# Scattering whole rows into expert slots, with one contiguous load per expert on GpSimd's queue

## The chip, the cores and the metric

The kernel runs on one core of one Trainium2 chip. Its five engines run their own instruction streams and meet at semaphores: TensorE (PE, with its weight loads as PEld), VectorE (DVE), ScalarE (ACT), GpSimd (POOL) and SyncE (SP). SP, ACT and POOL can issue DMAs, and all of these run on the core's 16 DMA engines. The metric is the device time of one execution in microseconds (us).

## What is computed

Two pre-norm layers on 8 sequences of 256 tokens with 256 features, all in float32:

```
x = x + linear_attention_0(layernorm(x))    # 16 heads of 16
x = x + moe(layernorm(x))                   # 64 experts, top 8, capacity 512
x = x + linear_attention_1(layernorm(x))    # 16 heads of 128, gated
x = x + gated_mlp(layernorm(x))             # 1024 hidden
```

The second line is the one that changes. A token's 8 best experts are chosen from its softmax. Each (token, expert) pair gets a slot, the pair's rank among the tokens of that expert, and a pair whose rank is 512 or more is dropped. Each expert runs its gated MLP (96 hidden) over its 512 slots, and a token adds up its 8 result rows, weighted by its probabilities. Of 64 x 512 = 32,768 slots, at most 16,384 hold a token.

## The kernel before

There are three stages, one after the other.

**Layer 0** goes by sequence, in turns b = 0 to 7 and a last one that finishes. In turn b the scores of sequence b, the output and second layernorm of b - 1 and the slots of b - 2 are worked on together. PE and ACT run turns 2 to 6 as a loop (`Fori(2, LASTB)`), DVE and POOL turns 3 to 5. The other turns are written out.

In one turn POOL does three things in order. It takes the reciprocal square root for the second layernorm (`rsqrt(... "a_var2" ...)`, line 447). When DVE has written the slot numbers of b - 2 (`a_slots3`, line 1482), it runs `a_scatter` (line 439): 16 indirect DMAs, one for each of 2 tiles of 128 tokens and 8 choices, each writing 128 token numbers of 4 bytes into the table `slot_ids` in HBM. Then it takes the reciprocal square root for the first layernorm of a later sequence. DVE's `a_norm2` (line 1308) waits for the first of these and writes the normalized rows `xh2`, which SP stores into `xhat_rows` in HBM (line 357). The table is first filled by two DMAs of SP with a number that no token has (line 353).

**Experts**: after all scatters have landed, SP loads the table into SBUF (line 370). For each expert, `gather` on POOL copies its 512 token numbers (line 492) and issues four indirect DMAs (line 497), each of which fetches 128 rows of 1 KB from `xhat_rows` into `xg`, two experts deep. A slot without a token is out of bounds and fetches nothing; `xg` is cleared once for that. PE transposes the expert's rows (`b_trans`, line 742), multiplies them with the gate and up weights in three passes (`b_hidden`, line 754) and with the down weights (`b_out`, line 767), in the order `b_trans(e+1)`, `b_hidden(e)`, `b_out(e-1)`. ACT and DVE split rows, weights and hidden values into a high and a low part. SP loads each expert's weights (288 KB), stores its 512 result rows into `y_rows` in HBM (line 384, 512 KB) and loads a piece of layer 1's weights (416 KB) with every second expert.

```
def b_trans(e, s):
    pe.wait_ge(b_rows[s], (e - s) * 32 + 64)
```

`gather(e, s)` for a later expert waits until the transposes of expert e - 2 are done.

**Layer 1**: POOL gathers each token's 8 rows from `y_rows` (line 532), DVE adds them up, and attention and MLP follow in loops over the sequences.

Of the kernel before, what the change touches and what calls it, by code (L numbers as in the profile page):

```python
# [10 lines left out]
I32 = mybir.dt.int32  # L11
U32 = mybir.dt.uint32
# [4 lines left out]
P = 128  # L17
NB, SEQ, D = 8, 256, 256
T = NB * SEQ
# [21 lines left out]
EXPERT_WORDS = 2 * (DC * 2 * FE + D) + (E + 2) * CT + 4 * CT * D + 2 * CAP  # L41
# [3 lines left out]
DROPPED = 65536.0  # L45

# [53 lines left out]
def build(nc, x, consts, ids, w0, b0qk, b0v, w0out, b0out, slopes0, gatew, moe_in, moe_down,  # L100
          slopes1, w1, norm1, identity, out,
          xhat_rows, slot_ids, y_rows):
    with ExitStack() as ctx:
# [12 lines left out]
        tokens = sb("tokens", [P, T // P], I32)  # L116
# [90 lines left out]
        xh2 = take([TB, D])  # L207
# [15 lines left out]
        scat = [take([TB * TOPK], I32) for _ in range(2)]  # L223
        tok = [take([TB], I32) for _ in range(2)]
        no_id = take([CAP * E // P // 2])
# [6 lines left out]
        all_ids = take([E, CT], I32)  # L232
        idx = [take([CT], I32) for _ in range(2)]
# [31 lines left out]
        x_first x_loaded ident_loaded consts_loaded small_loaded w0_loaded w0o_loaded norm_loaded table_filled no_id_ready xg_cleared nslope_ready decay0_exp  # L265
# [4 lines left out]
        a_sel_steps a_ntop a_exp a_selb a_rank_ps a_pos_steps a_slot_steps a_scat a_tok a_ids a_stored a_x1sum  # L270
        b_first_ids b_all_ids b_idx b_x_ps b_xhi b_xlo b_whi b_wlo b_dhi b_dlo
# [11 lines left out]
        b_stored = [sem(f"b_stored{i}") for i in range(2)]  # L283
        d_row = [sem(f"d_row{i}") for i in range(TB * TOPK)]
# [42 lines left out]
        NSMALL = 6  # L327

        B2 = 2
        FIRST_IDS = 4  # L330
        LASTB = NB - 1

# [4 lines left out]
        def _(sp):  # L337
# [11 lines left out]
            sp.wait_ge(S["no_id_ready"], 1)  # L349
            n = no_id.shape[1]  # L350
            tab = slot_ids.rearrange("(a p n) o -> a p (n o)", a=E * CAP // (P * n), p=P)
            for a in range(tab.shape[0]):
                sp.dma_start(tab[a], no_id.bitcast(I32)).then_inc(S["table_filled"], 16)

            def store_xhat(b):
                sp.wait_ge(S["a_xh2"], b + 1)
                sp.dma_start(xhat_rows[bass.ds(b * SEQ, SEQ), :].rearrange("(t p) d -> p t d", p=P),
                             xh2).then_inc(S["a_stored"], 16)

            with sp.Fori(0, NB) as b:  # L360
                store_xhat(b)


            sp.wait_ge(S["a_scat"], NB)
            sp.wait_ge(S["decay1_ready"], 4)
            sp.wait_ge(S["a_stored"], 16 * NB)

            def load_ids(first, last, loaded):

                sp.dma_start(all_ids[:, first:last, :], slot_ids[first * CAP:last * CAP, :].rearrange(  # L370
                    "(e p c) o -> p e (c o)", p=P, c=CT)).then_inc(S[loaded], 16)
# [15 lines left out]
            def expert_step(e, s, more_weights=True):  # L387

                if more_weights:
                    load_expert(e + 2, s)  # L390
                store_expert(e - 1, 1 - s)
# [19 lines left out]
            expert_step(E - 2, 0, more_weights=False)  # L411
            load_layer1(E // B2 - 1)
            expert_step(E - 1, 1, more_weights=False)
# [12 lines left out]
        def own(b):  # L426
            return 1 if isinstance(b, int) and b == LASTB else 0

        def a_scatter(pool, b, pairs=range(TB * TOPK)):

            if pairs[0] == 0:
                if not own(b):
                    after(pool, "a_ids", b * (16 * TB * TOPK))
                pool.wait_ge(S["a_scat"], b + 1)
                pool.tensor_copy(tok[own(b)], tokens[:, bass.ds(b * TB, TB)]).then_inc(S["a_tok"], 1)
                pool.wait_ge(S["a_tok"], b + 1)
# [13 lines left out]
        def _(pool):  # L450
            pool.memset(one[:], 1.0)
            pool.memset(half[:], -0.5).then_inc(S["half_ready"], 1)
            pool.memset(no_id, 1.0).then_inc(S["no_id_ready"], 1)
# [30 lines left out]
            pool.wait_ge(S["a_stored"], 16 * NB)  # L484
# [1369 lines left out]
```

## Time and profile before

| | |
|---|---|
| median of 3 runs | 1613.29 us (1609.67 to 1613.32) |
| span of the profiled execution | 1678.1 us, 29622 instructions |
| PE busy | 1406.9 us, 84% of the span |
| DVE busy | 1048.8 us, 62% |
| ACT busy | 907.2 us, 54% |
| POOL busy | 708.6 us, 42% |
| HBM read, written | 86.97 MB, 37.95 MB |

The page gives one profiled execution: its own time is shown as the span from the first to the last instruction. Medians are of executions without a profile. Layer 0 takes the first 390 us of the span, the experts the next 450 us, layer 1 the rest. A busy share is an average over these three stages.

### The profile page before, as it was taken

The numbers are of one execution on the slowest core, as the hardware profiler recorded it, in microseconds if no ns is written. First come the engines' busy times: TensorE is split into PE (matmuls) and PEld (weight loads), VectorE is DVE, ScalarE is ACT, GpSimd is POOL, SyncE is SP. The second block draws the span as 40 slices with busy tenths as digits, with TensorE's granted clock in tenths as the row PEclk, the third lists the DMA queues.
The fourth block names the chain that finished last, engine by engine and source line by source line (L and its number), as shares of the span: only waits on it lengthen the run. The fifth ranks groups of instructions, "written<-read, shape, count | busy, mean of one in ns | idle before, by whom it ended". The sixth has DMA issues, their size and how long they took to land.

```text
span 1678.1 us, 29622 instructions
## 1 busy us (share of the span) xinstructions
PE 1406.9 (84%) x9056; PEld 1255.2 (75%) x9056; DVE 1048.8 (62%) x2172; ACT 907.2 (54%) x1767; POOL 708.6 (42%) x761
## 2 busy tenths in 40 slices
PE   5988877612787888888829999999999999999997
PEld 4776666511676666766619999998999999899996
DVE  5555555551566566665547677676767767677665
ACT  6554444311455555555416666666666666666663
POOL 2034444455766666666355234152523415242010
PEclk9998888755999999999959999999999999999998
DMA  2000000012556566566521010010101001010000
GB/s 99 7 8 7 7 6 6 7 21 36 186 188 199 183 196 207 188 200 189 186 73 38 2 35 23 15 44 13 41 3 31 25 13 44 13 38 7 7 1 7
DMA packets 67671, 108.95 MB, mean 65 GB/s; under 512 B 27205, under 2 KB 46469, under 8 KB 67488
## 3 DMA queue, kind: packets, MB, share of 16 engines
q1 hardware_dynamic: 44224, 74.24, 13.6%
q0 software_dynamic: 22528, 33.72, 7.4%
q8 instruction: 30, 0.49, 0.1%
q10 hardware_dynamic: 864, 0.29, 0.1%
q14 instruction: 25, 0.20, 0.1%
HBM read 86.97 MB, written 37.95 MB: 74 GB/s over the span
## 4 chain that ended last, share of the span: by engine, by line
PE 56%; issue 18%; POOL 12%; DVE 5%; DMA 4%; ACT 3%; POOLq 1%; another core or an unknown queue 1%; DVEq 0%; ACTq 0%; SPq 0%
PE bank L834 15%; PE bank L839 7%; POOL experts L497 7%; PE bank L884 6%; PE bank L823 5%; POOL slot_ids L439 4%; PE bank L869 3%; PE bank L859 3%; DMA experts<-xhat_rows,experts 3%; PE bank L754 3%; PE bank L925 3%; PE bank L742 2%; ACT layer_r L1034 2%; PE bank L870 2%; PE bank L860 2%
## 5 line engine op out<-in xcount | busy, mean ns | idle before, releaser
L834 PE MATMUL bank<-layer_r 128*128 128x256 f32 x2048 | 309.7, 289 | 11.1 <-issue 5.1
L497 POOL DMA_INDIRECT experts<-xhat_rows,experts x256 | 268.4, 1048 | 119.8 <-issue 88.0
L1328 DVE TENSOR_TENSOR layer_r<-W,layer_r 128x1024 fp32r<-128x1024 f32 (+2 forms) x229 | 256.4, 1121 | 58.3 <-ACT layer_r L1166 57.7
L834 PEld LDWEIGHTS bank<-layer_r 128*128 128x128 f32 x2048 | 267.8, 192 | 16.1 <-issue 13.0
L559 POOL TENSOR_TENSOR layer<-layer 128x256 f32<-128x256 f32 x120 | 87.3, 728 | 422.5 <-ACT layer L1241 422.1
L1166 ACT ACTIVATE layer_r<-W 128x1024 fp32r<-128x1024 f32 (+2 forms) x226 | 221.8, 982 | 56.9 <-PE bank L884 36.3
L754 PE MATMUL bank<-experts_r 128*96 128x512 f32 x768 | 210.7, 427 | 0.0
L532 POOL DMA_INDIRECT layer<-y_rows,layer x128 | 170.4, 1331 | 38.2 <-issue 29.4
L742 PE MATMUL bank<-ident,experts 128*128 128x128 f32 x512 | 78.0, 302 | 124.3 <-DMA experts<-xhat_rows,experts 113.8
L839 PE MATMUL bank<-layer_r 128*128 128x256 f32 x1024 | 175.7, 284 | 0.0
L754 PEld LDWEIGHTS bank<-experts_r 128*96 128x96 f32 x768 | 132.2, 177 | 51.3 <-issue 1.4
L742 PEld LDWEIGHTS bank<-ident,experts 128*128 128x128 f32 x512 | 63.3, 154 | 132.5 <-issue 124.4
L439 POOL DMA_INDIRECT slot_ids<-W x128 | 128.1, 1001 | 49.1 <-issue 42.8
L839 PEld LDWEIGHTS bank<-layer_r 128*128 128x128 f32 x1024 | 146.0, 192 | 0.0
L1565 DVE TENSOR_TENSOR experts_r<-bank,experts_r 128x512 fp32r<-128x512 f32 x128 | 82.4, 685 | 92.5 <-ACT experts_r L1107 56.9
L1107 ACT ACTIVATE experts_r<-bank 128x512 fp32r<-128x512 f32 x128 | 69.4, 594 | 109.0 <-PE bank L742 62.7
L447 POOL TENSOR_TENSOR rstd<-var,half 128x2 f32<-128x2 f32 x40 | 30.4, 761 | 218.7 <-DVE var L1300 200.7
L1224 ACT ACTIVATE layer<-bank 128x512 f32<-128x512 f32 x128 | 76.5, 598 | 79.3 <-PE bank L839 74.7
L1034 ACT ACTIVATE layer_r<-W 32x256 fp32r<-32x256 f32 x256 | 115.6, 497 | 2.4
L884 PE MATMUL bank<-layer_r 128*128 128x256 f32 x672 | 106.9, 294 | 0.0
L767 PEld LDWEIGHTS bank<-experts_r 96*128 96x128 f32 x768 | 100.3, 189 | 8.3 <-DVE experts_r L1589 1.1
L767 PE MATMUL bank<-experts_r 96*128 96x256 f32 x768 | 101.9, 282 | 0.9 <-DVE experts_r L1589 0.9
(140 smaller groups left out, 2680.5 us busy)
## 6 DMA issues: line engine op xcount, KB each, us to landing
y_rows<-experts SPq DMA_DIRECT2D x64, 512.0 KB
W<-in_w SPq DMA_DIRECT2D x32, 416.0 KB
experts<-in_moe_in SPq DMA_DIRECT2D x64, 192.0 KB
experts<-in_moe_down SPq DMA_DIRECT2D x64, 96.0 KB
experts<-xhat_rows,experts POOLq DMA_INDIRECT x256
xhat_rows<-W SPq DMA_DIRECT2D x8, 256.0 KB
slot_ids<-W POOLq DMA_INDIRECT x128
layer<-y_rows,layer POOLq DMA_INDIRECT x128, 3.6
```

The source lines that it names most:

```text
L439: pool.indirect_dma_start(slot_ids, bass.IndirectOffsetOnAxis(ap=scat[own(b)][:, c:c + 1].bitcast(U32), axis=0), tok[own(b)][:, c // TOPK: ...
L497: pool.indirect_dma_start(xg[s][:, c, :], None, xhat_rows, bass.IndirectOffsetOnAxis(ap=idx[s][:, c:c + 1].bitcast(U32), axis=0), bounds_c ...
L532: pool.indirect_dma_start(rows[:, at, :], None, y_rows, bass.IndirectOffsetOnAxis(ap=sidx[:, c:c + 1].bitcast(U32), axis=0), bounds_check= ...
L742: ins = pe.transpose(bank[c][:, t * P:(t + 1) * P], xg[s][:, t, c * P:(c + 1) * P], ident[:])
L754: ins = pe.matmul(bank[2 + 2 * s + w][0:FE, :], W[s][:, at:at + FE], x_[s][:, c, :], start=(n == 0), stop=(n == 3 * DC - 1))
L767: ins = pe.matmul(bank[6 + n][:, t * D:(t + 1) * D], h[s][0:FE, q * P:(q + 1) * P], W[s][0:FE, WE:], start=(k == 0), stop=(k == 2))
L834: pe.matmul(out, Whi1[s][:, c * step + at:c * step + at + P], x_[:, c, :], start=(n == 0 and c == 0 and x_ is hi), stop=False, skip_group_ ...
L839: ins = pe.matmul(out, Wlo1[s][:, c * step + at:c * step + at + P], hi[:, c, :], start=False, stop=(c == DC - 1), skip_group_check=True)
L884: ins = pe.matmul(bank[7][:, t * D:(t + 1) * D], g[h % 2][:, t * P:(t + 1) * P], W[h % 2][:, HW:] if W else out_weights(h), start=(h == 0 ...
L1034: ins = nc.scalar.activation(dst[r, h, :], src[r, m, :], ACT.Identity, scale=parity[r, odd:odd + 1])
L1166: nc.scalar.activation(Whi1[i % 2][:, 0:W.shape[1]], W, ACT.Copy).then_inc(S["d_whi"], 1)
L1328: return nc.vector.tensor_tensor(dst, src, hi.bitcast(F32), ALU.subtract)
```

## The change

1. `slot_ids`, `tokens`, `tok`, the table's filling, its loading and `xhat_rows` with its stores are gone.
2. `a_scatter` writes the rows themselves: each of its 16 indirect DMAs for a sequence writes 128 rows of 1 KB from `xh2` into the pair's slot of `y_rows`. `xh2` and the slot numbers are four sequences deep, each with a semaphore `a_sent`.
3. `y_rows` must hold finite numbers in unused slots, so it is cleared first: POOL sets `D1` to zero, SP writes it out 16 times (`ROW_FILLS` = 64 * 512 * 256 / (128 * 16 * 256) = 16; 2 MB each, 33.55 MB in all), and POOL waits for all of it ahead of turn 2.
4. In the expert stage POOL issues one plain DMA of 512 KB per expert, with 4 KB in one piece for each partition, in place of the copy and the four gathers. It still waits for the transposes of expert e - 2.
5. The loops of layer 0 are written out on PE, ACT, DVE and POOL, since the buffer of a sequence is `b % 4`.
6. The first expert weights are loaded once the last scores are masked; ACT and DVE no longer wait for the scatters.

```diff
+            sp.wait_ge(S["zeros_ready"], 1)
+            n = H1 * SEQ // D
+            rows_of = y_rows.rearrange("(a p n) d -> a p (n d)", p=P, n=n)
+            for a in range(ROW_FILLS):
+                sp.dma_start(rows_of[a], D1[:].rearrange("p a b -> p (a b)")).then_inc(S["rows_cleared"], 16)
+
+            sp.wait_ge(S["a_prob"], NB * 3 * NG)
...
             for s in range(2):
                 load_expert(s, s)
-            sp.wait_ge(S["a_ids"], 16 * NB * TB * TOPK)
-            load_ids(0, FIRST_IDS, "b_first_ids")
-            load_ids(FIRST_IDS, E, "b_all_ids")
+            all_sent(sp)
             load_expert(2, 0)
...
             for c in pairs:
                 pool.indirect_dma_start(
-                    slot_ids, bass.IndirectOffsetOnAxis(ap=scat[own(b)][:, c:c + 1].bitcast(U32), axis=0),
-                    tok[own(b)][:, c // TOPK:c // TOPK + 1], None, bounds_check=E * CAP - 1, oob_is_err=False,
-                ).then_inc(S["a_ids"], 16)
+                    y_rows, bass.IndirectOffsetOnAxis(ap=scat[b % SENDS][:, c:c + 1].bitcast(U32), axis=0),
+                    xh2[b % SENDS][:, c // TOPK, :], None, bounds_check=E * CAP - 1, oob_is_err=False,
+                ).then_inc(a_sent[b % SENDS], 16)
...
-            pool.memset(no_id, 1.0).then_inc(S["no_id_ready"], 1)
+            pool.memset(D1[:], 0.0).then_inc(S["zeros_ready"], 1)
...
             turn(1, True, True, False)
-            pool.wait_ge(S["small_loaded"], 16 * NSMALL)
-            pool.wait_ge(S["table_filled"], 16 * (E * CAP // (P * no_id.shape[1])))
-            turn(2, True, True, True)
-            with pool.Fori(3, LASTB - 1) as b:
+            pool.wait_ge(S["rows_cleared"], 16 * ROW_FILLS)
+            for b in range(2, LASTB - 1):
                 turn(b, True, True, True)
...
-            def gather(e, s):
+            all_sent(pool)
+
+            def load_rows(e, s):
                 if not isinstance(e, int) or e >= B2:
                     pool.wait_ge(S["b_x_ps"], e - 1)
-                    pool.wait_ge(b_rows[s], (e - s) * 32)
+                    pool.wait_ge(b_rows[s], (e - s) * 8)
                     pool.sem_inc(S["pool_carrier"], 1)
-                pool.tensor_copy(idx[s], all_ids[:, bass.ds(e, 1), :].rearrange("p a b -> p (a b)")
-                                 ).then_inc(S["b_idx"], 1)
-                pool.wait_ge(S["b_idx"], e + 1)
-                pool.sem_inc(S["pool_carrier"], 1)
-                for c in range(CT):
-                    pool.indirect_dma_start(
-                        xg[s][:, c, :], None, xhat_rows,
-                        bass.IndirectOffsetOnAxis(ap=idx[s][:, c:c + 1].bitcast(U32), axis=0),
-                        bounds_check=T - 1, oob_is_err=False).then_inc(b_rows[s], 16)
+                pool.dma_start(xg[s], y_rows[bass.ds(e * CAP, CAP), :].rearrange("(p c) d -> p c d", c=CT)
+                               ).then_inc(b_rows[s], 16)
...
-            with pe.Fori(2, LASTB) as b:
+            for b in range(2, LASTB):
                 turn(b, True, True, True)
...
-                           (("a_x2T_ps", b), ("a_stored", 16 * b)), "a_xh2")
+                if b >= SENDS:
+                    dve.wait_ge(a_sent[b % SENDS], SENT * (b // SENDS))
+                scale_rows(lambda t: x1[:, t, :], xh2[b % SENDS], mv2, rstd2, b, "a_rstd2", (), "a_xh2")
```

## Rows read from the trace of the kernel before

**Rows 1.** Busy us (count) of PE, PEld, DVE, ACT, POOL; clock, DMA share, GB/s.

```profile
420.00:845.00 425.00, 350.37 (x2010) 285.51 (x2008) 255.61 (x444) 218.40 (x440) 270.74 (x306) 0.93 0.60 191
...
872.00:1678.00 806.00, 783.67 (x5692) 744.31 (x5692) 560.18 (x1120) 512.13 (x927) 255.42 (x260) 0.99 0.07 21
```

**Rows 2.** Timeline of POOL over one expert: start us, us, engine, line, operation.

```profile
441.90 0.19 POOL L492 COPY experts<-experts 128x4 int32 x1 [0.18 <-issue]
442.96 1.02 POOL L497 DMA_INDIRECT experts<-xhat_rows,experts  x1 [0.87 <-issue]
...
448.31 0.18 POOL L492 COPY experts<-experts 128x4 int32 x1
```

**Rows 3.** Timeline of PE over one expert whose rows were there in time.

```profile
439.86 1.04 PE L742 MATMUL bank<-ident,experts 128*128 128x128 f32 x8
440.65 3.02 PE L754 MATMUL bank<-experts_r 128*96 128x512 f32 x12
...
444.95 1.04 PE L742 MATMUL bank<-ident,experts 128*128 128x128 f32 x8
```

**Rows 4.** Waits between 420 and 835 us: total us, times, longest us.

```profile
PEld bank L742 <- issue: 70.0, 33, 4.0
PE bank L742 <- DMA experts<-xhat_rows,experts: 55.3, 28, 3.8
```

**Rows 5.** The tile y_rows: issue ns min/median/max, first and last start us.

```profile
L384 SPq DMA_DIRECT2D y_rows<-experts x64: 14/305/697, 425.2 to 837.9; - x64
```

**Rows 6.** Timeline where the expert stage begins: POOL and PE.

```profile
399.62 1.08 POOL L497 DMA_INDIRECT experts<-xhat_rows,experts  x1 [0.92 <-POOL experts L492]
...
403.62 1.00 POOL L497 DMA_INDIRECT experts<-xhat_rows,experts  x1 [0.30 <-issue]
...
406.69 1.94 PE L742 MATMUL bank<-ident,experts 128*128 128x128 f32 x8 [54.29 <-DMA experts<-xhat_rows,experts]
...
418.35 1.10 PE L742 MATMUL bank<-ident,experts 128*128 128x128 f32 x8 [0.49 <-DMA experts<-xhat_rows,experts]
```

**Rows 7.** Chain that ended last, at the end of layer 0.

```profile
390.23 4.54 DMA slot_ids<-W
394.79 3.50 DMA experts<-slot_ids
```

**Rows 8.** DMA rates, 837 to 843 us in 40 slices, where two stores run.

```profile
GB/s 437 355 410 382 437 437 410 55 0 0 0 137 355 410 382 437 437 410 410 410 110 0 0 0 0 0 0 0 0 0 0 0 55 0 0 0 55 0 0 0
```

**Rows 9.** DMA rates, 0 to 30 us in 40 slices.

```profile
GB/s 0 0 130 219 121 63 135 369 436 399 392 348 230 12 35 0 210 153 248 401 440 382 440 259 88 0 0 0 0 0 0 0 0 0 0 0 0 0 0 0
```

**Rows 10.** Timeline of POOL in turn 2.

```profile
96.84 0.92 POOL L447 TENSOR_TENSOR rstd<-var,half 128x2 f32<-128x2 f32 x1 [7.65 <-DVE var L1300]
105.13 0.18 POOL L435 COPY W<-tokens 128x2 int32<-128x2 int32 x1 [7.37 <-DVE W L1482]
106.35 1.19 POOL L439 DMA_INDIRECT slot_ids<-W  x1 [1.04 <-issue]
...
125.80 0.97 POOL L439 DMA_INDIRECT slot_ids<-W  x1 [0.30 <-issue]
```

**Rows 11.** PE's turns 1, 2 and 3, columns as in Rows 1.

```profile
59.50:88.60 29.10, 27.25 (x167) 23.92 (x166) 18.56 (x57) 19.20 (x44) 1.80 (x3) 1.00 0.03 10
88.60:123.40 34.80, 29.06 (x168) 24.59 (x166) 21.89 (x60) 19.21 (x44) 14.78 (x17) 0.98 0.04 9
123.40:169.00 45.60, 34.61 (x164) 27.42 (x164) 23.76 (x68) 19.20 (x44) 20.80 (x22) 0.84 0.03 6
```

**Rows 12.** All DMA queues, 184 to 226 us: packets, MB, share of 16 engines.

```profile
q1 hardware_dynamic: 272, 0.26, 1.7%
q0 software_dynamic: 512, 0.01, 0.9%
```

**Rows 13.** Gathers of the expert stage: duration ns min/median/max.

```profile
L497 POOL DMA_INDIRECT experts<-xhat_rows,experts x256: 994/1002/1484, 399.6 to 818.3; - x128
```

**Rows 14.** Scatters of layer 0: busy us, mean ns, idle before.

```profile
L439 POOL DMA_INDIRECT slot_ids<-W x128 | 128.1, 1001 | 49.1 <-issue 42.8
```

More of the change, by code:

```diff
@@ L45 @@
 DROPPED = 65536.0
+SENDS = 4
+ROW_FILLS = E * CAP * D // (P * H1 * SEQ)
 CONSTS = {}
@@ L206, in build @@
         x1 = take([TB, D])
-        xh2 = take([TB, D])
+        xh2 = [take([TB, D]) for _ in range(SENDS)]
         x2T = take([DC, SEQ])
@@ L221, in build @@
         wsum = take([TB * TOPK])
-        scat = [take([TB * TOPK], I32) for _ in range(2)]
-        tok = [take([TB], I32) for _ in range(2)]
-        no_id = take([CAP * E // P // 2])
+        scat = [take([TB * TOPK], I32) for _ in range(SENDS)]
         take, take_r = stage(("experts", EXPERT_WORDS, F32), ("experts_r", EXPERT_R_WORDS, F32R))
@@ L231, in build @@
         Whi, Wlo = ([take_r([WE + D], F32R) for _ in range(2)] for _ in range(2))
-        all_ids = take([E, CT], I32)
-        idx = [take([CT], I32) for _ in range(2)]
         xg = [take([CT, D]) for _ in range(2)]
@@ L283, in build @@
         b_stored = [sem(f"b_stored{i}") for i in range(2)]
+        a_sent = [sem(f"a_sent{i}") for i in range(SENDS)]
         d_row = [sem(f"d_row{i}") for i in range(TB * TOPK)]
@@ L325, in after, with all_sent @@
                 eng.wait_ge(S[name], value)
-        NSMALL = 6
+        NSMALL = 5
         B2 = 2
-        FIRST_IDS = 4
         LASTB = NB - 1
+        SENT = 16 * TB * TOPK
+        def all_sent(eng):
+            for i in range(SENDS):
+                eng.wait_ge(a_sent[i], SENT * (NB // SENDS))
         block = ctx.enter_context(nc.Block())
@@ L346, in _ @@
             sp.dma_start(X[:, TB:, :], x[:, TB:, :]).then_inc(S["x_loaded"], 16)
[L349 to L371, printed above, removed]
+            sp.wait_ge(S["zeros_ready"], 1)
[4 more added lines that the diff above has]
+            sp.wait_ge(S["a_prob"], NB * 3 * NG)
             def load_expert(e, s):
@@ L385, in store_expert, with expert_step @@
                              yo[s]).then_inc(b_stored[s], 16)
-            def expert_step(e, s, more_weights=True):
-                if more_weights:
+            def expert_step(e, s, more=True):
+                if more:
                     load_expert(e + 2, s)
@@ L410, in _ @@
             load_layer1(E // B2 - 2)
-            expert_step(E - 2, 0, more_weights=False)
+            expert_step(E - 2, 0, more=False)
             load_layer1(E // B2 - 1)
-            expert_step(E - 1, 1, more_weights=False)
+            expert_step(E - 1, 1, more=False)
             store_expert(E - 1, 1)
@@ L666, in a_back2 @@
                 after(pe, "a_xlo", b + 3 if not isinstance(b, int) or b < LASTB - 1 else NB)
-                transpose4(bank[0], xh2).then_inc(S["a_x2T_ps"], 1)
+                transpose4(bank[0], xh2[b % SENDS]).then_inc(S["a_x2T_ps"], 1)
             def a_logits(b):
@@ L1092, in _ @@
             turn(1, True, True, True)
-            with act.Fori(2, LASTB) as b:
+            for b in range(2, LASTB):
                 turn(b, True, True, True)
@@ L1479, in a_slots3 @@
                 dve.wait_ge(S["a_slot_steps"], (b + 1) * SLOT_STEPS)
-                if not own(b):
-                    after(dve, "a_ids", b * (16 * TB * TOPK))
-                nc.vector.tensor_copy(scat[own(b)], wsum).then_inc(S["a_scat"], 1)
+                nc.vector.tensor_copy(scat[b % SENDS], wsum).then_inc(S["a_scat"], 1)
             def turn(b, stats, front, ahead, back, back2):
@@ L1549, in _ @@
             turn(2, True, True, True, True, True)
-            with dve.Fori(3, LASTB - 1) as b:
+            for b in range(3, LASTB - 1):
                 turn(b, True, True, True, True, True)
@@ L1607, in b_pair @@
                     b_down(e + 1, 1 - s)
-            for s in range(2):
-                ins = nc.vector.memset(xg[s], 0.0)
-            ins.then_inc(S["xg_cleared"], 1)
             for e in range(2):
```

36 lines of the change are left out of this document (10 added, 26 removed).

## The prediction

> **What bounds the kernel now.** I read the busy time by stretch first, since the page's shares mix three stages. Layer 1 is PE's: 783.67 us busy of 806 at clock 0.99, with the DMA engines 7% busy. The change does not touch it [rows 1]. In the expert stage no engine is full: PE is busy 350.37 us of 425, POOL 270.74, the DMA engines 60% [rows 1]. So what sets its pace is read from one expert. Results of expert 0 and expert 63 are stored at 425.2 and 837.9 us, which is (837.9 - 425.2) / 63 = 6.55 us per expert [rows 5]. POOL's timeline shows the same period: its copies of two experts stand 448.31 - 441.90 = 6.41 us apart, with four gathers and no long pause between [rows 2]. PE needs less. Where rows were there in time, its transposes follow each other after 444.95 - 439.86 = 5.09 us, without a gap [rows 3]. The list of waits agrees: before the transposes PE and its weight loads idled 55.3 + 70.0 us, the first put down to the gathers' landing [rows 4]. POOL's issue of four gathers is the bound of this stage, with their landing behind it.
>
> In layer 0 a turn of PE takes 29.1 us without a scatter (turn 1), 34.8 and 45.6 with one (turns 2 and 3), and turns 4 to 6 repeat the last at 41.4 to 43.6 [rows 11]. POOL is nearly full too: from its reciprocal root to the slot numbers 105.13 - 96.84 = 8.3 us, to the first scatter 1.2, to the end of the 16th 125.80 + 0.97 - 106.35 = 20.4, and another root of 0.9: 30.8 us [rows 10].
>
> The profiled span is 1678.1 us, the median 1613.3, so 64.8 us are in the profiled execution alone or nearly so. I look for them in those turns: what they have above POOL's 30.8 is 4.0 + 14.8 + 12.8 + 10.6 + 10.9 = 53 us. The expert stage's pace is POOL's own chain of issues, so I carry its gain from the span to the median unchanged.
>
> **The expert stage.** Per expert, one copy and four gathers go and one plain DMA comes. No row shows a plain DMA from POOL. Below, it costs what one gather's issue costs (median 1.00 us [rows 13], with its gap 1.3); above, what four cost, (448.31 - 442.96) = 5.35 us [rows 2]. I take 1.3, as it has 128 pieces like one gather. Even 5.35 would only just show, for then PE is next: its 5.09 us at full clock [rows 3]. Its mean busy time is 350.37 / 62.8 experts (2010 matmuls, 32 each) = 5.58 us, which contains stretches at a lower clock (mean 0.93) [rows 1]. Those are the two ends. I take 5.3, because PE without pauses will hold its clock more often than it does now. The gain is 63 x (6.55 - 5.3) = 79 us, ends 92 and 61.
>
> Can the DMA engines carry it? Per expert they move 512 KB of rows (now about half of that, since empty slots fetch nothing), 512 KB of results, 288 KB of weights and 208 KB of layer 1's: 1.56 MB. At 191 GB/s they are 60% busy [rows 1], so full they would move 318 GB/s and need 4.9 us. That hides under 5.3, with little to spare. The load of expert e still waits for the transposes of e - 2, two periods less one transpose ahead of its use, about 9 us; issue and landing together need 1.3 + 3.1 (below), so it is hidden, and costs the excess if the queues double that.
>
> **The way in.** Now the last scatter ends at 390.23 + 0.97 = 391.2 us, the table is read from 394.79 on [rows 7], and PE's first transposes start at 406.69 [rows 6]: 15.5 us. After the change: 3.6 for the scatters' landing, as now (394.79 - 391.2); 1.3 to issue the load; its landing, 2.07 as for the gather (403.62 + 1.00 to 406.69 [rows 6]) and 1.0 for 384 KB more at 400 GB/s. That is 8.0: a gain of 7.5, or 3.5 if the issue costs as much as four gathers. Then the transposes of expert 2 come 418.35 - 406.69 = 11.7 us after those of expert 0 [rows 6], behind two experts' gathers. With loads at hand PE's own work there is 2 x 1.94 + 3.5 to 3.9, so a gain of 4 (0 to 4).
>
> **The fill.** 33.55 MB go out behind the load of x, which ends near slice 25 of 40, 18.7 us [rows 9]. Two stores of results running alone move 355 to 437 GB/s [rows 8]. At 400 the fill takes 84 us, and with 1 us to land it ends at 103.7. POOL wants to start its root of turn 2 at 96.84 [rows 10]; DVE's `a_norm2` waits for it, and everything in DVE's and PE's order behind that. So 7 us are lost once; 0 at 437 GB/s, 17 at 355. The Trainium skill ("DMA: Bandwidth & Descriptors", Bandwidth, on where 436 GB/s comes from) lets HBM bind a transfer between HBM and SBUF at about 358 GB/s; by that, an estimate, 94 us and a loss of 17. The trace does not agree for these short stores: eleven of their fifteen full slices stand at 410 or 437 [rows 8].
>
> **The scatters.** Still 16 issues in each of 8 sequences. A scatter of 4-byte elements takes 1.00 us [rows 14], a gather of 1 KB rows 1.00 [rows 13]; so nothing in the sum. The copy of token numbers goes (1.2 us from it to the first scatter, of which the wait's part stays); at 0.03 us more per issue 4 us would come. I put 0, with 5 us either way. Four buffers of `xh2` keep DVE from waiting: the scatter of b - 4 was issued a turn and a half earlier. Dropped stores of `xhat_rows`, the cleared `xg` and the earlier weights are hidden under turns and under the way in, and cost or give nothing.
>
> **Sum.** -79 - 4 - 7.5 + 7 + 0 = -83.5 us: against the profiled execution 1678.1 - 83.5 = 1594.6, against the median 1530. From the ends of the terms: -92 - 4 - 7.5 + 0 - 5 = -108.5 to -61 - 0 - 3.5 + 17 + 5 = -42.5, so 1505 to 1571.
>
> **Rivals.**
> *Written-out turns give time too.* If the 53 us in layer 0's turns are paid without a profile and go with the loops or with the 4-byte writes, the time is 1530 - 53 = 1477. For it: turns 3 to 6 come by a jump back, turn 1 does not [rows 11]. Against it: the median has no room for much of them, and between 184 and 226 us no queue of instruction fetches appears at all [rows 12]. The Trainium skill ("Runtime: NRT & Kernel Launch", Instruction fetch mechanics) says that a jump to a page that is not held forces a fetch before execution goes on. By that rule fetches should stand in that stretch; the trace has none there. Chance 0.12.
> *The fill is slow.* The other side: if stores of 16 KB pieces alone only make half of 400 GB/s, the fill ends at 18.7 + 168 + 1 = 188 and turn 2 loses 91 us, which gives 1530 - 7 + 91 = 1614. The kernel is slower than before once that loss passes 90.5 us, below about 200 GB/s. Against it: every inner slice of the two stores [rows 8]. Chance 0.06.
> *The DMA engines take PE's place.* Row loads of 512 KB collide with stores of 512 KB, and the period stays at 6.1: the gain of the stage is 28 us and the time 1581. For it: 4.9 against 5.09. Against it: 4 KB pieces now stand where 1 KB rows are collected. Chance 0.11.
> *The change does not do what it says.* A plain DMA of POOL costs it the 6.4 us that four gathers and a copy cost. Then only the way in remains, against the fill: about 1609. Chance 0.05. The Trainium skill ("DMA: Bandwidth & Descriptors", SWDGE vs HWDGE vs iDMA) would give a plain transfer to SP or ACT, since GpSimd writes descriptors in software into SBUF and VectorE can lock it out. The gathers go the same way and reach 1.48 us at most against a median of 1.00 [rows 13].
>
> **Numbers.** The forecast (1505 to 1571, likeliest 1530) has the remaining 0.66. A measurement of this kernel tells about 0.3%, 4.8 us, from no change. Faster: 0.66 + 0.12 + 0.11 and 0.01 of the fourth, 0.90. The rest of the fourth and about half of the second end within 0.3%, 0.06; slower keeps 0.04, nearly all of it the second. The range 1484 to 1582 takes in the forecast, half of the first rival and nearly all of the third.
>
> **What would show it.** Right: about 5.3 us between stores of results and PE 95% busy between 420 us and the stage's end; one POOL DMA of about 1 us per expert; a wait of POOL for the fill near 100 us, under 20 us long; first transposes about 8 us after the last scatter. Wrong: stores 6 us apart with the DMA share near 0.9; a POOL that is busy throughout the expert stage; PE idle for tens of us in turn 2; turns of 30 us in the profile with the median falling by as much as the span.

## The result, and the profile after

The changed kernel takes 1506.33 us (median; 1503.9 to 1507.21) against 1611.48 us (1609.24 to 1613.32) for the kernel before. The ratio is 0.935, 95% interval 0.9335 to 0.9364. The forecast was 1530 and the range 1484 to 1582: the sign and the main place, the expert stage, were right, and 24 us more came than forecast. The time lies close to the low end of the forecast's 1505 to 1571.

The page of the changed kernel: the span, and busy time, share and instructions of each engine.

```profile
span 1505.4 us, 28723 instructions
PE 1350.4 (90%) x9056; PEld 1222.2 (81%) x9056; DVE 1043.4 (69%) x2170; ACT 901.5 (60%) x1767; POOL 462.6 (31%) x497
```

Now the span lies 0.9 us below the median; before, it lay 65 us above it. So the spans of the two profiles must not be subtracted: 1678.1 - 1505.4 = 172.7 us, of which the medians show 105.2. The profiled execution of the changed kernel is one of the four in its median (1507.21 us); that of the kernel before was a slow one, as its span lies 4% above those of the 27 executions of this kernel that ran beside the experiments (1602.7 to 1613.8 us). The first experiment below gives a profile near the median, of the same work in another form.

The tile y_rows: issue ns (min/median/max), first and last start us. These rows answer [rows 5, 13, 14].

```profile
L418 POOL DMA_INDIRECT y_rows<-W x128: 972/973/1965, 107.8 to 317.9; - x128
L469 POOL DMA_DIRECT2D experts<-y_rows x64: 537/537/598, 321.0 to 644.2; - x64
L372 SPq DMA_DIRECT2D y_rows<-experts x64: 337/356/365, 342.9 to 666.2; - x64
```

Results are stored every (666.2 - 342.9) / 63 = 5.13 us, where it was 6.55 [rows 5]. A plain load costs POOL 0.54 us per expert instead of four gathers of 1.00. A scatter of 1 KB rows costs POOL by the median what one of 4-byte words cost, 0.97 (the means are 1.01 and 1.00 [rows 14]).

A window inside the expert stage, columns as in [rows 1], and its longest waits (total us, times, longest us):

```profile
350.00:640.00 290.00, 286.09 (x1789) 238.04 (x1788) 220.35 (x389) 186.93 (x391) 30.11 (x56) 1.00 0.90 299
```

```profile
POOL experts L469 <- PE bank L708: 260.6, 56, 5.8
...
ACT experts_r L1076 <- DMA experts<-in_moe_in: 41.2, 34, 2.6
...
PE bank L720 <- DVE experts_r L1531: 3.6, 8, 1.0
```

PE is busy 286.09 of 290 us at clock 1.00, POOL 30. POOL now waits for PE, not PE for POOL [rows 4]. What is left of PE's pauses hangs on ACT's wait for the expert weights. The DMA share went from 0.60 [rows 1] to 0.90.

POOL's timeline at turn 2 and at the end of layer 0, then PE's first transposes. They answer [rows 10] and [rows 6].

```profile
99.70 0.69 POOL L426 TENSOR_TENSOR rstd<-var,half 128x2 f32<-128x2 f32 x1 [11.97 <-DMA y_rows<-D]
107.80 1.19 POOL L418 DMA_INDIRECT y_rows<-W  x1 [7.41 <-issue]
...
317.89 0.97 POOL L418 DMA_INDIRECT y_rows<-W  x1 [0.30 <-issue]
320.97 1.16 POOL L469 DMA_DIRECT2D experts<-y_rows  x2 [2.10 <-DMA y_rows<-W]
```

```profile
326.00 1.94 PE L708 MATMUL bank<-ident,experts 128*128 128x128 f32 x8 [40.15 <-DMA experts<-y_rows]
```

The fill holds POOL until 99.70 us. The first transposes come 326.00 - 317.89 = 8.1 us after the last scatter's issue; before it was 16.5 [rows 6, 7]. PE had stood idle for 40.15 us by then: at the end of layer 0 POOL's scatters set the time alone.

### The profile page after: what moved, and what is told of

It reads as the page before. It is cut to its first block, busy times and chain, and to the rows that moved or that the text cites. A ratio compares the mean times of both kernels' runs of the same rounds, so it can differ in the third digit from the quotient of the medians.

```text
span 1505.4 us, 28723 instructions
## 1 busy us (share of the span) xinstructions
PE 1350.4 (90%) x9056; PEld 1222.2 (81%) x9056; DVE 1043.4 (69%) x2170; ACT 901.5 (60%) x1767; POOL 462.6 (31%) x497
## 4 chain that ended last, share of the span: by engine, by line
PE 61%; DMA 10%; DVE 9%; ACT 8%; issue 6%; POOL 2%; SPq 2%; another core or an unknown queue 0%; DVEq 0%; POOLq 0%; ACTq 0%
PE bank L800 17%; DMA experts<-in_moe_in 9%; PE bank L805 8%; PE bank L850 6%; PE bank L789 6%; ACT layer_r L999 4%; PE bank L835 4%; PE bank L825 4%; PE bank L891 3%; PE bank L826 2%; PE bank L836 2%; PE bank L622 2%; POOL y_rows L418 2%; PE bank L601 1%; DVE experts L1543 1%
## 5 line engine op out<-in xcount | busy, mean ns | idle before, releaser
L720 PE MATMUL bank<-experts_r 128*96 128x512 f32 x768 | 194.2, 402 | 4.3 <-DVE experts_r L1531 3.9
L720 PEld LDWEIGHTS bank<-experts_r 128*96 128x96 f32 x768 | 121.1, 163 | 52.7 <-issue 6.7
L418 POOL DMA_INDIRECT y_rows<-W x128 | 129.4, 1011 | 79.2 <-issue 44.1
L469 POOL DMA_DIRECT2D experts<-y_rows x64 | 34.5, 539 | 291.4 <-PE bank L708 289.3
L708 PE MATMUL bank<-ident,experts 128*128 128x128 f32 x512 | 68.2, 277 | 42.3 <-DMA experts<-y_rows 40.2
L789 PE MATMUL bank<-layer_r 128*128 128x512 f32 x384 | 97.4, 404 | 1.5 <-DVE layer_r L1292 1.5
L708 PEld LDWEIGHTS bank<-ident,experts 128*128 128x128 f32 x512 | 58.3, 143 | 42.9 <-issue 42.8
L1653 DVE TENSOR_TENSOR layer<-bank,D 128x256 f32<-128x256 f32 x128 | 54.2, 424 | 54.0 <-PE bank L826 54.0
```

Of the source, the lines that this page charges most:

```text
L418: pool.indirect_dma_start(y_rows, bass.IndirectOffsetOnAxis(ap=scat[b % SENDS][:, c:c + 1].bitcast(U32), axis=0), xh2[b % SENDS][:, c // T ...
L708: ins = pe.transpose(bank[c][:, t * P:(t + 1) * P], xg[s][:, t, c * P:(c + 1) * P], ident[:])
L720: ins = pe.matmul(bank[2 + 2 * s + w][0:FE, :], W[s][:, at:at + FE], x_[s][:, c, :], start=(n == 0), stop=(n == 3 * DC - 1))
L789: ins = pe.matmul(bank[1 + n % 6][:, :], x_[:, c, t * P:(t + 1) * P], W[s][:, c * 512:(c + 1) * 512], start=(k == 0), stop=(k == 3 * DC - 1))
```

## The experiments

The experiments ran in three rounds on three chips (e1 to e4; e8 to e11; e6, e7, e12 and e13), each round with the kernel before beside it. Its medians were 1610.02, 1606.80 and 1609.95 us there and 1611.48 with the result. Where two runs of different rounds lie less than 5 us apart, the reading therefore rests on their traces and not on the medians.

### Layer 0: what the loops, the scatters and the ring of buffers do

**e1_loops_written_out**: the kernel before with its layer-0 loops written out, as the change does, and nothing else.

```
-            with pe.Fori(2, LASTB) as b:
-                turn(b, True, True, True)
+            for b in range(2, LASTB):
+                turn(b, True, True, True)
```
(and the same on ACT, DVE and POOL)

> The kernel before, with the loops of layer 0 on PE, ACT, DVE and POOL written out and nothing else changed. Theory (the 65 us by which the profiled span exceeded the median are paid under the profile alone and come with the scatters of 4-byte elements): median 1611 us within 4, span again 1670 to 1685, turns 3 to 6 again 41 to 46 us. Rival (the jumps back cost it): turns near 30 us and a span near 1615; if they are paid without a profile too, a median of 1555 to 1575.

Measured: 1610.33 us, ratio 1.0002 (0.9986 to 1.0018), with a span of 1606.8 us in the profile. The forecast was right that the 65 us are not in the median. They do not come with the 4-byte writes, which this kernel still makes: its span is 71.3 us shorter. The rival's signs came, turns near 30 us (from block 0 to block 4 the scatters start 30.7 us apart) and a shorter span, but no lower median. That the jumps back, or the loops at all, make a profile longer is not shown: each of the two profiles is of one execution, and the other executions of the looped kernel have spans of at most 1613.8 us. The forecast was not right on the place either: from first to last scatter 55.9 of the 71.3 went, but the period of the expert stage, whose loops are the same in both, fell as well, from 6.55 [rows 5] to 6.36 us:

```profile
L384 SPq DMA_DIRECT2D y_rows<-experts x64: 337/362/363, 366.3 to 766.9; - x64
```

(766.9 - 366.3) / 63 = 6.36. Why the expert stage was 12 us longer in that one execution is open; no run was made for it. This kernel's profile stands within 4 us of its median, so it is the one against which the change is taken apart below.

POOL's timeline in this kernel (the first scatter of all, the first of blocks 4, 6 and 7, the one after POOL's long pause, and the last), PE's first transposes, and the first scatters of blocks 4, 6 and 7 of the changed kernel:

```profile
103.73 1.19 POOL L439 DMA_INDIRECT slot_ids<-W  x1 [1.04 <-issue]
...
226.43 1.04 POOL L439 DMA_INDIRECT slot_ids<-W  x1 [0.89 <-POOL W L435]
...
284.31 1.04 POOL L439 DMA_INDIRECT slot_ids<-W  x1 [0.88 <-POOL W L435]
...
308.02 0.98 POOL L439 DMA_INDIRECT slot_ids<-W  x1 [0.88 <-POOL W L435]
313.86 0.98 POOL L439 DMA_INDIRECT slot_ids<-W  x1 [4.86 <-issue]
...
331.74 0.97 POOL L439 DMA_INDIRECT slot_ids<-W  x1 [0.30 <-issue]
```

```profile
347.44 1.94 PE L742 MATMUL bank<-ident,experts 128*128 128x128 f32 x8 [52.72 <-DMA experts<-xhat_rows,experts]
```

```profile
229.03 1.04 POOL L418 DMA_INDIRECT y_rows<-W  x1 [8.19 <-DVE W L1445]
...
275.55 1.00 POOL L418 DMA_INDIRECT y_rows<-W  x1 [2.07 <-DVE W L1445]
...
298.73 0.97 POOL L418 DMA_INDIRECT y_rows<-W  x1 [0.31 <-issue]
```

From the first scatter of block 4 to the last of block 7 it is 331.74 - 226.43 = 105.3 us here and 317.89 - 229.03 = 88.9 after the change. The forecast has no term for these 16.4 us. DVE's timeline of the written-out kernel gives a first lead: it may not write the slot numbers of a block before the scatters of the block before have landed. In blocks 0 to 4 it waits for no landing; in blocks 5 and 6 it does:

```profile
251.65 0.17 DVE L1482 CAST W<-W 128x16 int32<-128x16 f32 x1 [6.01 <-DMA slot_ids<-W]
...
282.94 0.17 DVE L1482 CAST W<-W 128x16 int32<-128x16 f32 x1 [5.68 <-DMA slot_ids<-W]
```

**e10_slot_numbers_one_deep**: the changed kernel with that wait put back.

```
                 dve.wait_ge(S["a_slot_steps"], (b + 1) * SLOT_STEPS)
+                if 0 < b < LASTB:
+                    dve.wait_ge(a_sent[(b - 1) % SENDS], SENT * ((b - 1) // SENDS + 1))
```

> The changed kernel with one wait added: DVE writes the slot numbers of a block only when the scatters of the block before are done, as before the change (the last block excepted, as there). Theory: the four-deep ring of slot numbers is what lets POOL issue the last four blocks back to back (88.9 us from the first scatter of block 4 to the last of block 7, against 105.3 us in the kernel before with its loops written out), and 11 to 16 us come back: 1516 to 1523 us. Rival: those 16 us came with the tok copies that POOL no longer makes and with its pause of 4.9 us that waits for nothing visible: 1504 to 1509 us.

Measured: 1511.23 us (1508.65 to 1512.93), 4.9 above the changed kernel and in neither range.

```profile
229.23 1.04 POOL L418 DMA_INDIRECT y_rows<-W  x1 [8.19 <-DVE W L1447]
321.73 0.97 POOL L418 DMA_INDIRECT y_rows<-W  x1 [0.30 <-issue]
```

Blocks 4 to 7 take 92.5 us, 3.6 more than in the changed kernel, and DVE waits 3.11 and 1.85 us for the landing in blocks 5 and 6. So the ring alone explains a fifth of the 16.4 us. The next two runs were made for the rest.

**e7_small_scatters** and **e12_small_scatters_one_deep**: scatters of one 4-byte word instead of a row, in the changed kernel and in e10.

```
-                    y_rows, bass.IndirectOffsetOnAxis(...),
-                    xh2[b % SENDS][:, c // TOPK, :], None, ...
+                    slot_ids, bass.IndirectOffsetOnAxis(...),
+                    xh2[b % SENDS][:, c // TOPK, 0:1].bitcast(I32), None, ...
```

> The changed kernel with scatters that write one 4-byte word per slot into the table of slot numbers' buffer instead of the 1 KB row; the rows are left out (the experts work on zeros), all else stays, the fill and the waits too. Theory (rows travel no slower than 4-byte words; in the written-out kernel before a 4-byte scatter landed 4.5 us after its issue, against 2.4 us for rows): PE's first transposes come 10 us after the last scatter's issue instead of 8.1, and the time is 1507 to 1510 us. Rival (rows cost time in the turns or at the landing): 1490 to 1503 us.

> Both edits, 4-byte scatters as in e7_small_scatters (the rows left out) and slot numbers written only when the scatters of the block before have landed, as in e10_slot_numbers_one_deep (1511.2 us; its blocks 4 to 7 took POOL 92.5 us). Theory (the late landing of 4-byte scatters, times the wait for it in each block, is where the kernel before lost the rest of its last four blocks): 95 to 99 us for blocks 4 to 7 and 1515 to 1521 us. Rival (the landing does not differ, and the rest went into the tok copies and their waits on POOL): 92 to 93 us and 1510 to 1513 us.

Measured: e7 1506.26 us (1505.12 to 1508.74), no different from the changed kernel, just below the theory's 1507 to 1510; e12 1521.58 us (1521.27 to 1523.64), just above the theory's range and far from the rival's. The chains that ended last show the landing of the last scatter, from issue, at the end of layer 0: the changed kernel first, then e7.

```profile
317.89 2.43 DMA y_rows<-W
```

```profile
316.65 4.57 DMA slot_ids<-W
```

A 4-byte scatter lands 4.57 us after its issue (4.50 in the written-out kernel before), a scatter of 1 KB rows 2.43; the medians of all 128 are 4.6 and 2.4. The words also go into another buffer than the rows, the table of slot numbers, and no run tells the size of the element from the place it goes to. In the changed kernel nobody waits for the landing but at the very end. There e7 takes 325.91 - 316.65 = 9.3 us to the first transposes instead of 8.1, and blocks 4 to 7 are 1.3 us shorter, so the time is the same. With slot numbers one deep DVE waits for the landing in blocks 5 and 6 (5.41 and 7.11 us); POOL's timeline of e12:

```profile
229.65 1.04 POOL L418 DMA_INDIRECT slot_ids<-W  x1 [8.18 <-DVE W L1447]
...
287.95 1.02 POOL L418 DMA_INDIRECT slot_ids<-W  x1 [9.11 <-DVE W L1447]
...
330.30 0.97 POOL L418 DMA_INDIRECT slot_ids<-W  x1 [0.30 <-issue]
```

Blocks 4 to 7 take 100.7 us. Set side by side: small landing late alone 87.6, one deep alone 92.5, both 100.7, the written-out kernel before 105.3. So 11.8 of the 16.4 us are the wait for a landing together with a landing that is 2 us later, and either the ring or the rows take most of it away. The last 4.6 us were not separated. The kernel before still has a copy of token numbers with 1.1 us to the first scatter in each block, and the pause of 4.86 us above. That pause is 4.6 us longer than the usual 0.30, as large as the whole rest, and it begins while SP's loads of the first experts' weights are under way. Their issue in the written-out kernel before:

```profile
306.02 0.35 SPq L376 DMA_DIRECT2D experts<-in_moe_in  x1
...
307.36 0.43 SPq L378 DMA_DIRECT2D experts<-in_moe_down  x1
```

Their last packet starts at 311.20 us in the trace. In the changed kernel the same loads go out earlier, at 265.01 us, and POOL does not pause. So point 6 of the change may hold this part. What keeps POOL waiting is not shown, and no run was made for it.

**e6_fill_doubled**: how fast is the fill, and is there slack behind it?

```
-ROW_FILLS = E * CAP * D // (P * H1 * SEQ)
+ROW_FILLS = 2 * E * CAP * D // (P * H1 * SEQ)
...
-    args.append(nc.dram_tensor("y_rows", (E * CAP, D), F32, kind="Internal").ap())
+    args.append(nc.dram_tensor("y_rows", (2 * E * CAP, D), F32, kind="Internal").ap())
```

> The changed kernel with a rows buffer of twice the size and 32 fills of 2 MB instead of 16, so 67 MB are zeroed ahead of the scatters. Theory (the fill runs at the 427 GB/s that its end showed, and past the moment at which POOL wants it every microsecond goes straight into the time): the fill ends at 99.7 + 33.55 MB / 427 GB/s = 178 us, POOL's root of turn 2 waits some 80 us for it, and the time is 1506 + 78 = 1580 to 1588 us. Rival: later turns and the back-to-back scatters of the last blocks make part of the delay up: 1535 to 1575 us.

Measured: 1583.81 us (1582.71 to 1584.97), 77.5 above the changed kernel, as the theory said. POOL's root of turn 2 starts at 177.54 instead of 99.70 us, 77.8 later for 33.55 MB: 431 GB/s. Nothing of it is made up later.

```profile
177.54 0.69 POOL L426 TENSOR_TENSOR rstd<-var,half 128x2 f32<-128x2 f32 x1 [88.24 <-DMA y_rows<-D]
```

### The expert stage: what sets 5.13 us, and what the loads' form and queue cost

**e2_four_gathers**: the changed kernel with four gathers of rows per expert in place of the load.

```
-                pool.dma_start(xg[s], y_rows[bass.ds(e * CAP, CAP), :]...)
+                pool.tensor_scalar(idx[s], idx[s], float(B2 * CAP), None, ALU.add).then_inc(S["b_idx"], 1)
+                pool.wait_ge(S["b_idx"], e + 1)
...
+                for c in range(CT):
+                    pool.indirect_dma_start(xg[s][:, c, :], None, y_rows, ...idx[s][:, c:c + 1]...)
```

> The kernel after, but each expert's 512 rows are fetched from their slots by four indirect DMAs of POOL, with an index operation ahead of them, as before the change. Theory (POOL's chain of issues was the bound of the expert stage): stores of results 6.4 to 6.6 us apart, a median of 1587 to 1597 us. Rival (the contiguous rows, or anything else about the data's layout, gave the gain): stores 5.1 to 5.6 us apart, a median of 1506 to 1537.

Measured: 1594.44 us (1590.68 to 1596.63), ratio 0.9908 (0.9885 to 0.9932). The issue of the stores:

```profile
L374 SPq DMA_DIRECT2D y_rows<-experts x64: 337/356/366, 349.1 to 749.9; - x64
```

(749.9 - 349.1) / 63 = 6.36 us per expert, the period of the written-out kernel before to the digit and just under the theory's 6.4. POOL's waits from 350 to 640 us:

```profile
POOL experts L475 <- issue: 39.4, 123, 2.2
POOL experts L475 <- POOL experts L471: 39.3, 45, 0.9
POOL experts L471 <- PE bank L722: 5.4, 8, 1.2
```

What it waits for is its own issue and its own index operation, and hardly PE. POOL's issue of four gathers was the bound of the stage, and 88 of the 105 us come from taking it out.

**e3_four_loads** and **e13_four_loads_from_sp**: the load cut into four of 32 partitions, on POOL's and on SP's queue.

```
-                pool.dma_start(xg[s], y_rows[bass.ds(e * CAP, CAP), :].rearrange(...))
+                for c in range(CT):
+                    r = P // CT
+                    pool.dma_start(xg[s][c * r:(c + 1) * r], y_rows[bass.ds(e * CAP + c * P, P), :].rearrange(...))
```

> The kernel after, with the load of 512 KB cut into four plain loads of 128 KB, all from POOL: four times the issues. Theory (POOL has 4.5 us of 5.1 idle per expert, and a plain load costs it 0.54 us plus a gap): 2.5 to 3.5 us of issues per expert stay hidden, median 1506 us within 4. Rival (each DMA of POOL costs what a gather does, or smaller loads land late): stores 5.4 to 6.4 us apart, a median of 1523 to 1586.

> The row loads on SP's queue as in e4_loads_from_sp (1496.2 us, 5.02 us per expert, TensorE busy throughout), each cut into four loads of 32 partitions as in e3_four_loads (1525.9 us, 5.41 us per expert). Theory A (each load is more packets for the DMA engines whoever issues it: 4 more loads' worth of short ones took the DMA time of an expert from 4.57 to 4.98 us in e3): DMA share 0.96 or more and 5.15 to 5.4 us per expert, 1505 to 1520 us. Theory B (the pieces cost on POOL's queue alone): 5.02 to 5.05 us per expert, 1494 to 1499 us.

Measured: e3 1525.89 us (1524.0 to 1530.35); e13 1520.59 us (1518.01 to 1522.21). The theory of e3 (no difference) fell: 20 us went, though POOL was busy for only 103.82 of 290 us; the rival's 5.4 us came. The windows of e3, of e13 and of e4 (below; one load on SP's queue), columns as in [rows 1]:

```profile
350.00:640.00 290.00, 273.55 (x1695) 225.95 (x1694) 210.76 (x372) 177.87 (x371) 103.82 (x212) 1.00 0.93 284
```

```profile
350.00:640.00 290.00, 274.49 (x1698) 226.43 (x1697) 212.66 (x372) 181.25 (x372) 0.00 (x0) 1.00 0.98 284
```

```profile
350.00:640.00 290.00, 289.65 (x1826) 242.99 (x1825) 227.61 (x400) 195.73 (x399) 0.00 (x0) 1.00 0.91 306
```

Both move fewer bytes per us than the changed kernel (284 against 299 GB/s) at a higher DMA share. On SP's queue it is the same as on POOL's, 5.37 us per expert (5.41 in e3), so theory A of e13 holds in its numbers (the time is 0.6 us above its 1520): cutting the load costs DMA time, whoever issues it. Time of 16 engines per expert is share by period: 0.91 x 5.02 = 4.6 us in e4, 0.98 x 5.37 = 5.3 in e13. The reason that theory A gave does not hold: by the packets in the two traces, the short ones (4 bytes, 71 per expert in e4, 117 in e13) take only 0.06 us more, while the packets of 4 KB, 250 per expert in both, take 229 ns each instead of 187, which is 0.6 us. Why they are slower is open. A piece is both a quarter of the load and confined to 32 of the 128 partitions, and no run tells the two apart.

**e11_weights_pieces_later**: less DMA work in the stage.

```
             with sp.Fori(0, E // B2 - 2) as i:
                 expert_step(i * 2 + 1, 1)
-                load_layer1(i)
                 expert_step(i * 2 + 2, 0)
...
             store_expert(E - 1, 1)
+            for i in range(W1_PIECES):
+                load_layer1(i)
```

> The changed kernel with the 32 pieces of layer 1's weights (416 KB each, one per two experts) loaded after the last expert instead of between the experts, so that each expert moves 208 KB less. Theory (in the changed kernel the DMA engines set 5.13 us per expert, by landing the expert weights late): 5.02 us per expert, that is the stores' first and last issue 316 us apart, and ACT's waits for the expert weights fall by more than half. Rival (POOL's issue of the row loads sets it): 5.1 us per expert and the waits stay. The whole time says little, since layer 1 then waits for 13 MB, some 35 to 45 us.

Measured: 1533.71 us in all, with the load of 13 MB uncovered. In the stage:

```profile
L372 SPq DMA_DIRECT2D y_rows<-experts x64: 332/356/366, 343.3 to 658.9; - x64
```

```profile
350.00:640.00 290.00, 290.00 (x1832) 243.62 (x1831) 228.47 (x401) 200.09 (x399) 30.66 (x57) 1.00 0.81 265
```

```profile
ACT experts_r L1075 <- DMA experts<-in_moe_in: 15.5, 47, 0.6
```

5.01 us per expert, PE never idle, ACT's wait for the weights 15.5 us instead of 41.2. So PE's own need is 5.01, and what the changed kernel has above it, 0.12 us per expert, is the weights landing too late. The trace of the changed kernel says at which experts: about nine tenths of ACT's wait (37.0 us) stand at weights that SP sends right behind a piece of layer 1's weights. e11 takes away that order together with the bytes, so it does not tell which of the two makes the weights late.

**e4_loads_from_sp** and **e9_loads_from_act**: the same load on another queue. On SP it stands behind the weights' loads and ahead of the store; on ACT behind the copy of the transposed rows.

```
             def expert_step(e, s, more=True, rows=False):
                 if more:
                     load_expert(e + 2, s)
+                if rows:
+                    load_rows(e + 3, 1 - s)
                 store_expert(e - 1, 1 - s)
```
```
                     b_copy(e + 1, 1 - s)
+                    if rows:
+                        load_rows(e + 3, 1 - s)
                     b_gate_up(e + 1, 1 - s)
```

> The kernel after, with the loads of rows issued from SP, each right after the weights' loads and ahead of the wait for a result. Theory (which queue issues the load doesn't matter while it goes out soon after the transposes that free the buffer): median 1506 us within 5, stores 5.1 to 5.2 us apart. Rival (SP's order holds the loads, the weights and the stores up, so a queue of its own is worth something): stores 5.4 to 6.0 us apart, a median of 1523 to 1560.

> The row loads are issued by ACT, behind its copy of the transposed rows, so they have a queue of their own that is not SP's and not POOL's. Theory A (what costs the changed kernel 0.11 us per expert against loads on SP's queue is POOL's kind of queue): 5.02 us per expert, 1494 to 1499 us. Theory B (it is that a second queue runs beside SP's, so that weights, stores and rows land later than when one queue sends them in order): 5.1 us per expert, 1503 to 1509 us. Above 1510 us the issue in ACT's own order would cost.

Measured: e4 1496.18 us (1495.26 to 1496.62), ratio 0.9293 (0.9272 to 0.9314), below both of its expectations; e9 1505.73 us (1503.68 to 1506.72), theory B. The stores of e4, then of e9:

```profile
L372 SPq DMA_DIRECT2D y_rows<-experts x64: 337/355/366, 338.5 to 654.7; - x64
```

```profile
L372 SPq DMA_DIRECT2D y_rows<-experts x64: 337/356/366, 341.0 to 664.7; - x64
```

5.02 us per expert on SP's queue, 5.14 on ACT's, 5.13 on POOL's. The median landing of the transfers from 350 to 640 us, by tile (KB each, us), for e4 and e9 with ACT's wait for the weights: the changed kernel, e4, e9.

```profile
experts<-y_rows POOLq DMA_DIRECT2D x56, 512.0 KB, 4.5
...
experts<-in_moe_in SPq DMA_DIRECT2D x55, 192.0 KB, 4.9
```

```profile
experts<-y_rows SPq DMA_DIRECT2D x57, 512.0 KB, 4.5
...
experts<-in_moe_in SPq DMA_DIRECT2D x58, 192.0 KB, 4.7
```

```profile
ACT experts_r L1074 <- DMA experts<-in_moe_in: 16.9, 27, 1.8
```

```profile
experts<-y_rows ACTq DMA_DIRECT2D x56, 512.0 KB, 4.0
...
experts<-in_moe_in SPq DMA_DIRECT2D x55, 192.0 KB, 5.0
```

```profile
ACT experts_r L1061 <- DMA experts<-in_moe_in: 39.0, 29, 2.2
```

With one queue, which sends the weights before the rows, ACT waits 16.9 us for the weights; with a second queue, POOL's or ACT's, it waits 41.2 or 39.0. These medians of the landing mix two kinds of loads, and in e4 and e9 the trace has the landing of only half of them. Counted like for like, for the weights sent right behind a piece of layer 1's, the medians are 4.97 us in the changed kernel, 4.68 in e4 and 5.01 in e9. So it is that the rows have a queue of their own, and not POOL's kind of queue, that costs 0.11 us per expert: 63 x 0.11 = 7 of the 10 us. Another 1.9 lie in the way in: from the last scatter's issue to the first transposes 6.2 us in e4 and 6.6 in e9, against 8.1. That part does go with POOL's queue.

**e8_sp_and_late_wait**: e4, with POOL's wait for the fill behind the root of turn 2.

```
+                if b == 2:
+                    pool.wait_ge(S["rows_cleared"], 16 * ROW_FILLS)
                 if scatter:
                     a_scatter(pool, b - 2)
...
-            pool.wait_ge(S["rows_cleared"], 16 * ROW_FILLS)
             for b in range(2, LASTB - 1):
```

> The row loads on SP's queue, as in e4_loads_from_sp (1496.2 us), and POOL's wait for the fill moved from the head of turn 2 to just ahead of that turn's first scatter, so that the second-layernorm root of turn 2 no longer waits for the fill. If the fill's 4.4 us in layer 0 are paid because that root is late, the first scatter starts some 4 us earlier and the time is 1490 to 1494 us. Rival: the scatter itself would wait for the fill, or the turns make the delay up, since POOL issues back to back in the last four blocks: 1495 to 1498 us.

Measured: 1492.68 us (1491.54 to 1493.12), ratio 0.927 (0.9235 to 0.9305), inside the theory's range. POOL's timeline:

```profile
94.25 1.01 POOL L439 TENSOR_TENSOR rstd<-var,half 128x2 f32<-128x2 f32 x1 [7.55 <-DVE var L1263]
103.62 1.19 POOL L431 DMA_INDIRECT y_rows<-W  x1 [8.35 <-issue]
```

The root no longer waits for the fill, and the first scatter comes at 103.62, as early as in the written-out kernel before (103.73) and 4.2 us earlier than in the changed kernel. Against e4, from another round, the gain of 3.5 us in the median is no more than what the kernel before differs between these rounds (3.2); it rests on the traces, in which the first scatter comes 2.1 us earlier than in e4 and the last one 3.4. It is the fastest version here, 13.7 us below the changed kernel by the medians and 13 by the ratios to the kernel before (0.927 against 0.935).

## Why the forecast came out 24 us too high

Each term against what the change did from the written-out kernel before (span 1606.8) to the changed kernel (1505.4):

| Term | Forecast us | Measured us | From |
|---|---|---|---|
| Fill, to the first scatter | +7 | +4.1 | 107.80 - 103.73 |
| Blocks 0 to 3 | 0 | -1.5 | 121.2 against 122.7 |
| Blocks 4 to 7 | 0 (5 either way, all scatters) | -16.4 | 88.9 against 105.3 |
| Way in | -7.5 | -7.6 | 8.1 against 15.7 |
| First experts | -4 | -2.0 | 16.9 against 18.9 |
| 63 periods | -79 | -77.3 | 5.13 against 6.36 |
| Layer 1 | 0 | -0.7 | 839.2 against 839.9 |
| Sum | -83.5 | -101.4 | |

The remaining 3.8 us between -101.4 and the medians' -105.2 is how the two spans stand to their medians. Another 1.8 of the 24 us are the median of the kernel before, 1611.5 where the forecast subtracted from 1613.3.

**The step that failed** is the one on the scatters: "Four buffers of `xh2` keep DVE from waiting", and so nothing in the sum. The issue costs were right (0.97 us each, rows or words), but the step looked at what the four buffers must not cost, not at what the single buffer of slot numbers had cost. In the kernel before, DVE waits in blocks 5 and 6 for the landing of the block before (6.01 and 5.68 us in the rows above). Up to block 4 POOL itself waits some 7 us for the slot numbers, and the landing is over by then; when the work ahead runs out, POOL's scatters set the time alone and every wait adds. e10, e7 and e12 show 11.8 of the 16.4 us as this wait; the cause of the other 4.6 stays open, with POOL's pause beside the weights' loads as the likeliest. It was to be seen beforehand: PE's 54 us of idle time before the first transposes [rows 6] say that POOL's last scatters are the path.

**Expert stage**: the mechanism is shown by e2. That the term is right within 2 us is luck: both of its ends were 0.17 to 0.19 too high, 11 to 12 us over 63 experts, and the two errors cancel. 6.55 held time that only this one profiled execution shows, and 5.3 was too careful, since PE at full clock needs 5.01 (e11), close to the 5.09 of [rows 3]. The forecast had 5.09 at hand as its lower end. The price of a plain DMA on POOL, 1.3 us, was 0.54; POOL has so much time that it made no difference. One reading there counts twice: the 55.3 and 70.0 us of idle time [rows 4] are largely the same time on PE's two rows, since PE was idle for 425 - 350.37 = 74.6 us in all [rows 1]. Nothing rests on the sum.

**Fill**: 428 GB/s instead of the 400 taken, by this window of the changed kernel, columns as in [rows 1]:

```profile
46.00:87.00 41.00, 39.13 (x244) 34.95 (x244) 24.49 (x67) 25.16 (x57) 1.70 (x2) 1.00 1.00 428
```

The late root cost 4.1 us. The rule weighed there (the Trainium skill, "DMA: Bandwidth & Descriptors", Bandwidth: HBM binds at about 358 GB/s) does not hold for this core alone; the measurement decides. e6 confirms the other half of that step: past its point the fill goes into the time one to one. Its 1584 us are about what a fill at half the rate would have given.

**The rivals.** *Written-out turns give time too*: e1 says no, in the median nothing. *The fill is slow*: no, 428 GB/s. *The DMA engines take PE's place*: not at 5.13, but they are near. The late landing of the weights costs 0.12 us per expert already, and cutting the same bytes into four (e13, at a share of 0.98) lets them bind at 5.4. *The change does not do what it says*: no. Its rule (the Trainium skill, "DMA: Bandwidth & Descriptors", SWDGE vs HWDGE vs iDMA: plain transfers belong on SP or ACT) gives the right advice for SP, 10 us, but not for ACT, where the time is that of POOL's queue. What separates them agrees with another section of that page (Queues, rings and completion order: a DMA engine takes turns between the queues that hold work for it): with the rows on a second queue the weights would lose turns to them, and behind a piece of layer 1's weights they do land at 4.97 and 5.01 us against 4.68. No run shows the turns themselves.

## What to carry to other kernels

Before a span is split into terms, compare it with the median: where they are far apart, take the terms from a profile that stands near its median (here, that of the loops written out), and never from the difference of the two spans. Where one engine alone sets the end of a stage, price the waits that a ring of one buffer puts into its order, and not only its instructions; a wait that is hidden in the middle turns is paid in full in the last ones. When an engine is freed, look at who is nearly full beside it: here the DMA engines at 0.90, so that the way the load is cut and the queue that sends it decided the last 10 to 20 us.

## What the runs showed of the hardware that was not expected

- A scatter of 128 words of 4 bytes into the table of slot numbers landed later than one of 128 rows of 1 KB into the rows' buffer: 4.50 and 4.57 us from issue against 2.43. POOL's issue takes 0.97 us for either.
- Four loads of 128 KB, of 32 partitions each, take more of the DMA engines than one of 512 KB with the same bytes and runs of 4 KB: from SP 5.3 us of 16 engines per expert (0.98 x 5.37) against 4.6 (0.91 x 5.02). Nearly all of it is that each 4 KB packet takes 229 ns instead of 187.
- One core stored 2 MB pieces at 428 to 431 GB/s (the window above and e6).
